# Fewer filler products at the waits, and another order in the last sequence and in expert 0

## The edit

On TensorE the fillers after the setup transposes go from 20 to 9, those before the first keys from 4 to 2, those behind the first projection from 16 to 12, and the 14 ahead of the first expert's tokens go away. The first four `rows` now stand together before expert 0; in expert 0 the down product goes ahead of `rows(4)`, and on ScalarE its weighing ahead of the weights of expert 2. On VectorE `number(3)` goes ahead of expert 0, and the rounding rest of expert 1's weights behind the first tokens. The fourth transposes of the last sequence are issued at the end of its own step, and the copies of its transposed probabilities are shared out otherwise: three on VectorE, the fourth on ScalarE. In the last steps the row weights go ahead of the residual. The store of the last counts goes from SyncE's queue to ScalarE's. Three memsets move from the setup to step -1. In step -2 GpSimd issues two of the four gathers only after the reciprocal root.

```diff
--- before.py
+++ after.py
@@ -401,12 +401,11 @@
             load(1, 1, 0)
 
             def step(i, par, has):
-                if has(-4):
+                if has(-4) and i - 4 < NB - 1:
                     b, p = i - 4, par
                     wait(sp, cnt_copied, b + 1)
                     sp.dma_start(cum[b:b + 1, :, :], cnt[:, p, :]).then_inc(cnt_out[p], 16)
-                    if b + 1 < NB:
-                        sp.dma_start(cum_p[b + 1:b + 2, :], cnt[:, p, S - 1:S]).then_inc(cnt_out[p], 16)
+                    sp.dma_start(cum_p[b + 1:b + 2, :], cnt[:, p, S - 1:S]).then_inc(cnt_out[p], 16)
                 if i == NB + 2:
                     return
                 if has(-3) or i == NB + 3:
@@ -460,9 +459,9 @@
                 wait(pool, emb_clear, b + 1)
                 wait(pool, idx_copied, b - 1)
 
-            def gather(b, p):
-
-                for n in range(4):
+            def gather(b, p, tables):
+
+                for n in tables:
                     place = ids_all[:, b, n:n + 1] if known(b) and b < 2 else idx[:, p, n:n + 1]
                     nc.gpsimd.indirect_dma_start(
                         out=emb[:, p, STARTS[n]:STARTS[n] + WIDTHS[n]], out_offset=None, in_=EMBS[n],
@@ -482,12 +481,15 @@
                     wait(pool, h1_ready, b - 1)
                     nc.gpsimd.tensor_tensor(hb[:, p, :], h_all[:, bass.ds(b, 1), :].rearrange("p b n -> p (b n)"),
                                             pbias[:], ALU.add).then_inc(hb_ready, 1)
+                early = known(i) and i == -2
                 if has(3):
-                    gather(i + 3, 1 - par)
+                    gather(i + 3, 1 - par, range(2) if early else range(4))
                 if has(2):
                     b, p = i + 2, par
                     wait(pool, var1_ready, b + 1)
                     nc.gpsimd.tensor_tensor(rs1[:, p, :], ve1[:, p, :], minus_half[:], ALU.pow).then_inc(rs1_ready, 1)
+                if early:
+                    gather(i + 3, 1 - par, range(2, 4))
 
             pool.wait_ge(ids_ready, 1)
             for i in range(-AHEAD, FULL_LO):
@@ -580,7 +582,7 @@
                 nc.scalar.copy(yT[:, p, :], yT_ps).then_inc(yT_copied, 1)
 
             def step(i, par, has):
-                if has(-1):
+                if has(-1) and not (known(i) and i == NB):
                     probT_copy(i - 1, 2)
                     probT_copy(i - 1, 3)
                 first = known(i) and i == -1
@@ -609,6 +611,7 @@
                     exps(i, par, 2)
                 if known(i) and i == NB - 1:
                     exps(i, par, 3)
+                    probT_copy(i, 3)
                     yT_copy(i - 1, 1 - par)
                     route_exp(i - 3, 1 - par)
                     ln2T_copy(i - 2, par)
@@ -660,10 +663,15 @@
                 silus(e)
                 if not known(e) or e + 1 < NE:
                     tokens(e + 1, 1 - p)
+                if known(e) and e == 0:
+                    weigh(e, p, t)
                 if not known(e) or e + 2 < NE:
                     gate_up_weights(e + 2, p)
-                weigh(e, p, t)
-
+                if not (known(e) and e == 0):
+                    weigh(e, p, t)
+
+            act.wait_ge(cnt_copied, NB)
+            nc.scalar.dma_start(cum[NB - 1:NB, :, :], cnt[:, (NB - 1) % 2, :]).then_inc(cnt_out[(NB - 1) % 2], 16)
             gate_up_weights(1, 1)
             down_weights(1, 1)
             tokens(0, 0)
@@ -725,9 +733,6 @@
                     v.scalar_tensor_tensor(bias_neg[:, c, j, :], rel[:], slopes_n[:, n:n + 1], later[:], ALU.mult, ALU.add)
             dve.wait_ge(weights_in, 112)
             v.tensor_scalar(wq[:], wkqv[:, :, DM:2 * DM], QSCALE, None, ALU.mult).then_inc(setup_ready, 1)
-            v.memset(zeros[:], 0.0).then_inc(zeros_ready, 1)
-            v.memset(hT_b[F1:P, :], 0.0)
-            v.memset(dnT[F1:P, :, 1, :], 0.0).then_inc(pad_ready, 1)
             dve.wait_ge(setup_ready, 1)
 
             def scores(i, p, c):
@@ -857,6 +862,10 @@
 
             def step(i, par, has, t):
                 same, other = par, 1 - par
+                if known(i) and i == -1:
+                    v.memset(zeros[:], 0.0).then_inc(zeros_ready, 1)
+                    v.memset(hT_b[F1:P, :], 0.0)
+                    v.memset(dnT[F1:P, :, 1, :], 0.0).then_inc(pad_ready, 1)
                 first = known(i) and i == -1
                 if first:
                     values(i + 1, other)
@@ -899,7 +908,7 @@
                 if has(0):
                     minima(i, same, 3)
                 if known(i) and i == NB - 1:
-                    for c in range(2):
+                    for c in range(3):
                         wait(dve, probT_done, NC * i + c + 1)
                         wait(dve, pv_done, i)
                         v.tensor_copy(pT[:, c, :, :], probT_ps[c][:].rearrange("p (j s) -> p j s", j=HC)
@@ -921,6 +930,9 @@
                     queries(i + 1, other)
                 if has(-3) and not (known(i) and i == NB + 2):
                     see(i - 3, other)
+                late = known(i) and i >= NB
+                if has(-3) and late:
+                    row_weights(i - 3, other)
                 last = known(i) and i == NB
                 if last:
                     residual(i - 1, other, t(-1))
@@ -930,7 +942,7 @@
                     stats2(i - 1, other)
                 if has(2):
                     norm1(i + 2, same)
-                if has(-3):
+                if has(-3) and not late:
                     row_weights(i - 3, other)
                 if has(-2):
                     wait(dve, logit_copied, i - 1)
@@ -1020,17 +1032,16 @@
             number(1, 1)
             spread(3, 1)
             number(2, 0)
-            weights(1, 1)
             spread(4, 0)
+            number(3, 1)
             take_weights(0, 0, 0)
             tokens_rest(0, 0)
+            weights(1, 1)
 
             def expert(e, x, t):
 
                 p = x % 2
                 gates(e)
-                if known(e) and e == 0:
-                    number(3, 1)
                 if not known(e) or e + 1 < NE:
                     take_weights(e + 1, (x + 1) % XB, t + (x + 1) // XB)
                     tokens_rest(e + 1, 1 - p)
@@ -1071,7 +1082,7 @@
                 tr(bank[1][0:ER, r * P:(r + 1) * P], proj_rows[:, r, KC * P:EW], ident[:])
                 tr(bank[2][:, r * NE:(r + 1) * NE], gate_rows[:, r * P:(r + 1) * P], ident[0:NE, 0:NE])
             tr(bank[2][:, 128:128 + 3 * KC], bias_rows[:], ident[0:3 * KC, 0:3 * KC]).then_inc(setup_T, 1)
-            keep_busy(20)
+            keep_busy(9)
             pe.wait_ge(proj_ready, 1)
 
             def transposed(dst, src, done):
@@ -1217,14 +1228,14 @@
                 first = known(i) and i == -1
                 if has(0):
                     scores(i, same)
-                if has(-1):
+                if has(-1) and not (known(i) and i == NB):
                     probT(i - 1, other, 3)
                 if has(1):
                     wait(pe, ln1_ready, i + 2)
                     wait(pe, h1_ready, i - 1)
                     transposed(ln1T_ps, ln1[:, other, :], ln1T_done)
                 if first:
-                    keep_busy(4)
+                    keep_busy(2)
                     keys(i + 1, other)
                     values(i + 1, other)
                     queries(i + 1, other)
@@ -1239,7 +1250,7 @@
                         keep_busy(4)
                     hidden(i + 2, same)
                     if known(i) and i == -2:
-                        keep_busy(16)
+                        keep_busy(12)
                 if has(1) and not first:
                     keys(i + 1, other)
                 if has(-1):
@@ -1261,6 +1272,8 @@
                     transposed(yT_ps, y[:, other, :], yT_done)
                 if has(0):
                     probT(i, same, 2)
+                if known(i) and i == NB - 1:
+                    probT(i, same, 3)
                 late = known(i) and i >= NB
                 if has(-2) and not late:
                     route(i - 2, same)
@@ -1291,7 +1304,7 @@
 
                 wait(pe, onehot_ready, e + 1)
                 wait(pe, rows_ready, e)
-                wait(pe, hT_ready, (1 if e == 3 else e - 3) if known(e) else e - 3)
+                wait(pe, hT_ready, e - 3)
                 if known(e) and e == 0:
                     wait(pe, dnT_copied, 1)
                 for c in range(CC):
@@ -1318,7 +1331,7 @@
                          for w, x in ((guT_hi, xgT_hi), (guT_lo, xgT_hi), (guT_hi, xgT_lo))]
                 for m, dst in enumerate((gate_ps, mixed_ps, up_ps)):
                     if m == 1:
-                        wait(pe, rows_ready, min(max(e + 4, 3) if e else 3, NE) if known(e) else e + 4)
+                        wait(pe, rows_ready, min(e + 4, NE) if known(e) else e + 4)
                     for n, (w, x, k) in enumerate(parts):
```

(10 more changed lines are left out.)

## The program it belongs to

```python
h = tok_embed(x)                      # 4 tables, each with its projection; (32, 128, 256)
h = h + attn(layernorm(h))            # 16 heads, causal, bias slopes[h] * (j - i)
x = layernorm(h).reshape(N, H)        # N = 4096
probs = softmax(x @ gate_weight.T)
topw, topi = top_k(probs, 8);  topw = topw / topw.sum(-1, keepdims=True)
pos = (cumsum(one_hot(flat_e), axis=0) * one_hot).sum(-1) - 1     # place in the expert's buffer
buf[flat_e, pos] = flat_x             # (E, 256, H), later ones dropped
gate, up = split(einsum('ech,efh->ecf', buf, gate_up_proj))
eo = einsum('ecf,ehf->ech', silu(gate) * up, down_proj)
out = h + sum over the token's 8 choices of eo[flat_e, pos] * flat_w
```

## Where the time went without the edit

| what | value |
|---|---|
| median of 3 runs | 635.01 us (633.94 to 635.65) |
| the profiled execution | 632.18 us, span 630.4 us |
| TensorE products busy | 574.6 us, 91% |
| VectorE / ScalarE / GpSimd busy | 487.1 / 411.1 / 377.1 us |
| granted TensorE clock, 10 to 40 us | 1.00 |
| granted TensorE clock, 396 to 408 us | 0.50 |
| granted TensorE clock, 408 to 412 us | 0.93 |
| granted TensorE clock, 412 to 420 us | 1.00 |
| GpSimd's adds into the output (L526) | 64, 103.0 us busy, mean 1609 ns |
| GpSimd's fetches of rows (L516) | 64, 63.4 us busy, mean 991 ns |

### One profiled run, no edit

One profiled execution on the slowest core, in us unless ns is written; L12 is line 12 of the kernel. 1 busy time (PEld: TensorE's weight loads), 2 busy tenths in 40 slices (PEclk: granted clock), 3 DMA queues, 4 the chain that ended last, 5 costly groups with the idle time before them and its releaser, 6 DMA issues.

```text
span 630.4 us, 17029 instructions
## 1 busy us (share of the span) xinstructions
PE 574.6 (91%) x5164; PEld 502.8 (80%) x5164; DVE 487.1 (77%) x1688; ACT 411.1 (65%) x1185; POOL 377.1 (60%) x428
## 2 busy tenths in 40 slices
PE   5899999999999999999999986789999998998980
PEld 5888888888888888888878864679988887888870
DVE  6488999999899998999989996757776776766530
ACT  0188888878888788888878874156555555445440
POOL 7564655646566565655556211347777878778774
PEclk9999999999999999999999999599999999999996
DMA  4300011010100101001010011438887888877843
GB/s 110 112 3 19 21 30 30 19 37 19 37 19 19 37 19 37 19 19 37 19 37 21 21 37 38 133 92 183 179 189 176 177 170 181 178 179 158 175 71 42
DMA packets 54462, 48.84 MB, mean 77 GB/s; under 512 B 13847, under 2 KB 52122, under 8 KB 54428
## 3 DMA queue, kind: packets, MB, share of 16 engines
q0 software_dynamic: 16896, 18.07, 17.2%
q1 hardware_dynamic: 37532, 30.35, 16.2%
HBM read 35.60 MB, written 17.86 MB: 85 GB/s over the span
## 4 chain that ended last, share of the span: by engine, by line
PE 17%; POOL 16%; issue 11%; DMA 2%; ACT 2%; DVE 2%; POOLq 1%; SPq 0%; DVEq 0%; ACTq 0%
POOL out_dram L526 8%; POOL xg L516 6%; PE bank L1323 3%; DMA out_dram<-eo,rows_all 2%; PE bank L1111 1%; PE bank L1333 1%; ACT sc L544 1%; PE bank L1137 1%; PE bank L1182 1%; PE bank L1334 1%; POOL emb L467 1%; PE bank L1119 1%; PE bank L1092 1%; PE bank L1201 1%; PE bank L1061 1%
## 5 line engine op out<-in xcount | busy, mean ns | idle before, releaser
L544 ACT ACTIVATE sc<-sc,mn 128x128 f32<-128x128 f32 x512 | 160.0, 394 | 1.2 <-DVE mn L743 1.2
L467 POOL DMA_INDIRECT emb<-in_L_tok_emb_dram,idx x120 | 123.3, 1027 | 35.4 <-issue 33.7
L526 POOL DMA_INDIRECT out_dram<-eo,rows_all x64 | 103.0, 1609 | 31.3 <-DMA out_dram<-eo,rows_all 16.5
L551 ACT COPY pT<-bank 128x512 f32<-128x512 f32 x126 | 73.6, 585 | 31.4 <-PE bank L1111 29.6
L737 DVE TENSOR_TENSOR sc<-bank,bias_neg 128x512 f32<-128x512 f32 x128 | 83.6, 673 | 9.9 <-PE bank L1092 7.9
L476 POOL TENSOR_TENSOR rs<-ve,minus_half 128x1 f32<-128x1 f32 x32 | 17.5, 548 | 121.7 <-DVE ve L750 121.7
L516 POOL DMA_INDIRECT xg<-xrow,rows_all x64 | 63.4, 991 | 36.7 <-issue 18.6
L743 DVE TENSOR_REDUCE mn<-sc 128x4 f32<-128x512 f32 x128 | 83.1, 667 | 0.0
L1111 PE MATMUL bank<-ident,sc 128*128 128x128 f32 x512 | 73.3, 276 | 0.0
L653 ACT ACTIVATE eo<-bank,wcol 128x256 f32<-128x256 f32 x64 | 26.8, 471 | 66.0 <-DMA out_dram<-eo,rows_all 51.6
L1111 PEld LDWEIGHTS bank<-ident,sc 128*128 128x128 f32 x512 | 57.4, 141 | 10.7 <-issue 10.0
(11 more groups left out here) (168 smaller groups left out, 1492.9 us busy)
## 6 DMA issues: line engine op xcount, KB each, us to landing
gu<-_L_ffn_gate_up_proj_dram SPq DMA_DIRECT2D x32, 256.0 KB
dn<-in_L_ffn_down_proj_dram SPq DMA_DIRECT2D x32, 192.0 KB, 3.8
xrow<-xr SPq DMA_DIRECT2D x32, 144.0 KB, 1.8
gu<-_L_ffn_gate_up_proj_dram SPq DMA_DIRECT2D x64, 64.0 KB
out_dram<-h SPq DMA_DIRECT2D x32, 128.0 KB, 1.8
emb<-in_L_tok_emb_dram,idx POOLq DMA_INDIRECT x120, 2.3
xg<-xrow,rows_all POOLq DMA_INDIRECT x64, 3.2
out_dram<-eo,rows_all POOLq DMA_INDIRECT x64
```

Of the source, the lines that this page charges most:

```text
L467: nc.gpsimd.indirect_dma_start(out=emb[:, p, STARTS[n]:STARTS[n] + WIDTHS[n]], out_offset=None, in_=EMBS[n], in_offset=bass.IndirectOffset ...
L526: nc.gpsimd.indirect_dma_start(out=out, out_offset=bass.IndirectOffsetOnAxis(ap=rows_all[:, e, c:c + 1], axis=0), in_=eo[:, p, c, :], in_o ...
L544: last = nc.scalar.activation(sc[:, p, c, j, :], sc[:, p, c, j, :], ACT.Exp, bias=mn[:, p, c, j:j + 1], scale=-1.0)
L551: nc.scalar.copy(pT[:, c, :, :], probT_ps[c][:].rearrange("p (j s) -> p j s", j=HC)).then_inc(probT_copied, 1)
```

## Timing with the edit

Change in run time: +0.51%.

The changed kernel takes 637.98 us (634.6 to 639.8), the kernel before beside it 633.83 us (631.14 to 637.69). The ratio is 1.0051, with a 95% interval of 1.0028 to 1.0073. By the ratio this is 3.2 us, by the medians 4.15 us.

The account below looks back on a forecast made before the run. The prediction took GpSimd to bound the kernel from the first add of an expert's output on. Gains of 2.6 us (start), 0.6 (tail of attention) and 1.4 (handover) summed to 4.6 us, giving 630.4 us, range 627.3 to 633.6.

Parts of the forecast that it names:

- 2.6 us gained at the start: Start, through first transposes and shorter filler groups: the gain counted for the whole start, 2.6 us.
- 0.6 in the last sequences: Tail of attention: row weights first shorten the last normalization's 0.95 us wait for a row's store, giving 0.6 us.
- 1.4 at the handover: Handover from attention to experts: leaving out 14 fillers and reordering the first expert's work gives 1.4 us in all.
- the terms of the start, 2.2 and 0.6: Start: 9 fillers let the first transposes begin 2.2 us earlier, at the gather's landing; shorter filler groups give 0.6 us.
- those of the handover: Handover: dropped fillers give 2.0 us, half clock takes 1.9 back; no numbering between, down and weighing first: add 1.7 earlier.
- as zero: Tail of attention: the moved fourth transposes of the last sequence were counted as costing or gaining nothing.
- its first step: Start: with 9 fillers (2.8 us) TensorE is free at 11.9 us, the gather lands at 13 us; 2.2 us gained.
- GpSimd no longer holds the start back: Start: the reciprocal root, at 19.44 us behind four gathers, stops limiting since two of them now follow it.
- One for one from the first add to the end: Experts: bringing GpSimd's first add of an expert's output forward reaches the kernel's end nearly one for one.
- not quite without idle time: Experts: GpSimd has almost no idle time after the first add at 420.35 us; a round takes about 6.6 us.
- The strongest rival: Clock at half through first experts and falling in the start, first gather landing at 15 us: 637.0 us; slower, chance 0.06.

## Afterwards

### Why the prediction was wrong

The forecast was 630.4 us, in a range of 627.3 to 633.6, from 2.6 us gained at the start, 0.6 in the last sequences and 1.4 at the handover (the terms of the start, 2.2 and 0.6, are 2.8; those of the handover came to 1.7). It went out from 635.01 us; beside the changed kernel, the kernel before took 633.83 us. The kernel became slower by 0.51% (0.28 to 0.73%), to 637.98 us.

**The main cause is one copy on ScalarE.** The change lets ScalarE copy the last sequence's fourth transposed probabilities ahead of two short copies, those that release the output product of sequence 30 and the routing of sequence 29. In an execution of 639.36 us the copy has to wait 0.75 us for late transposes and takes 0.59 us, and TensorE waits 1.43 us for the second of the short ones. It waited 1.24 us for it before the change too, but that product now begins 11.13 us after the last scores instead of 9.76; with the copy behind the short ones it was 10.14 us. With this copy moved behind them and all else as in the change, the kernel took 632.02 us, ratio 0.9969 to the kernel before; with the whole order of the last sequence put back it took 632.21 us (0.9964). So 5.2 us hang on the place of this copy in the changed kernel, and the rest of the order adds nothing that is clear. The ten traces kept of all kernels point the same way: with the copy ahead, it takes 24.77, 26.07, 27.23, 27.50, 27.62 and 28.74 us from the last scores to the last counts, without it 23.63 to 24.65 us.

The prediction counted the moved transposes "as zero". That was the step that failed most: a term put at nothing, for which only the chain through TensorE was looked at, not what stood behind the moved copy in ScalarE's own order. The Trainium skill (PSUM — Partial Sum Buffer, Engine vs sequencer instructions) says that the queues of ScalarE, VectorE and GpSimd are strictly first in, first out; the trace agrees, with the short copies at 384.03 and 384.52 us right behind the long one at 383.55.

**The direct delay is the smaller part.** The last product of probabilities and values comes 0.65 us later than before in the quickest execution of the changed kernel (634.6 us), and 1.73 us later than with the copy behind the short ones, under the same fall of the clock from 380 to 384 us (0.58 and 0.60). The rest is TensorE's clock: in the execution of 639.36 us the granted clock was 0.53 on average from 384 to 398 us (before: 0.89), the output products took 2.05 and 2.08 us instead of 1.13, and the way from the last scores to the last counts took 28.74 us instead of 24.47. This 4.27 us is the largest part of the 6.8 us by which the spans of these two traces differ. With the copy behind it was 24.49 us, though the clock fell in that trace too (0.76 from 388 to 392 us, and 1.90 us for the last output product). Why the clock falls in just this place in one execution and not in another stays open. So does why the order costs more in the changed kernel: put alone into the kernel before, the same order cost 0.07% (-0.28 to 0.43%), with executions from 630.88 to 639.89 us.

**The start is the second cause: its first step was sized right, the conclusion was not.** TensorE came to the first transposes 2.26 us earlier (forecast: 2.2), though the 9 fillers took 4.2 us and not 2.8, as they still ran at half pace. The scores of sequence 0 began 1.45 us early in the quickest and 2.78 us early in the slower trace (forecast: 2.6). But the prediction said that GpSimd no longer holds the start back because two gathers now follow the reciprocal root, and did not ask what these two hold up. SyncE, whose program waits for them, loads the first experts' weights only after them: in the execution of 639.36 us from 23.30 us instead of 22.02, and in the quickest from 24.62 us. The DMA share was then 0.81 and 0.90 in 26 to 28 and 28 to 30 us (before: 0.87 and 0.38), among the next sequence's gathers. TensorE waited 1.40 us for those, the clock fell to 0.50, and the scores of sequence 1 began 1.90 us late (1.21 us in the quickest).

With all four gathers put back ahead of the reciprocal root and all else as in the change, there was no such wait and no fall, the loads began at 21.81 us, the DMA share was 0.85 and 0.45, these scores began 1.23 us early, and the kernel took 632.97 us (0.9991), 3.8 us less than the changed one by the ratios. No run moves both the copy and the gathers back, so whether the 5.2 and the 3.8 us add up is not known. That the moved loads are what delays the gathers is read from these shares and times and was not tried alone. With the old filler counts and the split gathers the fall remained, and the kernel took 636.82 us (1.0038): the fillers are not its cause. The Trainium skill (TensorE: Matmul & The Clock Gate, HAM oscillation) describes a loop in which waits for DMA put the array back to half clock; the trace agrees in kind: the granted clock was 1.00 from 26 to 28 us and 0.50 from 30 us on, around waits of 1.03 and 1.40 us, and four products behind them took 2.08 us.

**The row weights gave their gain, but it did not all arrive.** The forecast was 0.6 us. With the clock up, from the last output product to the last counts it took 6.81 us instead of 7.66, so 0.85 us. From there to the first `rows` it then took 4.75 us instead of 4.25. VectorE waits there for the store of the last counts, which the change moved to ScalarE's queue and for which the prediction has no term: it landed 1.9 us after its issue before, and 2.8 us in the quickest and 2.0 us in the slower execution of the changed kernel. With the last sequence's order put back it was 3.2 us, the stretch to the first `rows` took 5.12 us, and the whole way there from the last scores was 28.75 us, as before the change (28.72). The store was not moved back by itself.

**The handover was right in mechanism and near in size.** From the first `rows` to the first add it took 17.93 us in the quickest and 18.91 us in the slower execution instead of 19.77: 1.84 and 0.86 us gained, forecast 1.4, and the first product did run at half clock. With the 14 fillers put back the kernel took 639.1 us (1.0069), so leaving them out is not what cost the time.

**One for one from the first add to the end** did not hold closely: 211.54 and 211.72 us instead of 210.05. GpSimd is not quite without idle time there, as the prediction had it: before the change it waited 16.5 us in all for earlier adds to land, in the changed kernel 17.8 and 17.9 us. In the variants this last stretch lay between 209.9 and 212.1 us, and no run isolates what sets it.

**The other side was named in part.** The strongest rival was a clock at half in the start and through the first experts, for 637.0 us. The clock fell in the start, and it stayed at half through the first expert's products, but what decided was its fall in the last sequences, which was not priced; that 637.0 us lies near the measured 637.98 us is luck. With the clock known to fall nearby (0.50 from 396 us on before the change), a range that ended at 633.6 us was too narrow.

### What to carry to other kernels

Before an instruction is moved forward on an in-order engine, list what stands behind it there and whom that releases: here one copy of 0.59 us, placed ahead of two short ones, decided 5.2 us, although the same order alone in the kernel before had no clear cost. The same goes for gathers and loads, since whoever waits for them starts its own transfers later, and these may then meet the next ones (that this meeting is the cause here was read from the trace, not tried). Where TensorE is sparsely busy, price each delay a second time with the products behind it at half clock, and take several executions of such a kernel before a trace is called typical.

### What the runs showed of the hardware that was not expected

- The same program can lose its clock in different places. Two executions of the changed kernel had their last scores at 373.61 and 373.82 us; the clock was at 0.58 from 380 to 384 us in one, and at 0.53 from 384 to 398 us in the other. The first ended 4.6 us earlier (spans 632.6 and 637.2 us).
- The mean granted clock alone doesn't tell the time: the variant with the copy behind had 0.963 in a profiled execution of 633.08 us, the variant with the order of the last sequence alone 0.963 at 639.89 us. These kernels differ in more than the clock; that what counts is whether the chain runs through the slow stretch is a reading, not shown.
- In the first microseconds the granted clock reads 1.00 while products run at half pace. These are stretches of the kernel before:

```profile
9.00:12.00 3.00, 3.00 (x15) 2.98 (x15) 2.70 (x12) 0.00 (x0) 2.39 (x3) 1.00 0.62 141
12.00:15.00 3.00, 3.00 (x27) 3.00 (x26) 3.00 (x12) 0.00 (x0) 2.69 (x2) 1.00 0.01 1
```

  TensorE was busy throughout, with 15 products in the first 3 us and 27 in the next. This made the 9 fillers longer than forecast.
